# Gathering the leaves of a fifth tree, and forming three low parts on GpSimd

### What is the reference?

```python
h = tok(x); h = h + attn(layernorm(h)); h = h + ffn(layernorm(h))

def ffn(x):                                  # 4096 rows of 256
    logits = x @ W_in.T + b_in               # 8 trees x 255 nodes
    decisions = logits > 0
    acts = silu(logits)
    current = 0; dmap = one_hot(current)
    for d in range(7):
        moves = decisions[current]
        current = (current - (2**d - 1)) * 2 + moves + 2**(d + 1) - 1
        dmap = dmap + one_hot(current)
    return (acts * dmap) @ W_out.T
```

### What was edited?

Tree 5 joins `LEAVES`: its half 1 is no longer computed and its leaf rows are gathered, as for trees 1 to 4. The trees with both halves are now 0, 6 and 7. The low part of their half 1 is formed by GpSimd (`low_far`) in the order of the trees between the gathers, with a semaphore of its own, `far_lo`; in group 0 VectorE still forms it. ScalarE gets the leaf silu of tree 5 at the end of a group. The buffers are laid out again for a fifth set of gathered rows.

```diff
-LEAVES = (1, 2, 3, 4)
+LEAVES = (1, 2, 3, 4, 5)
+FARS = [p for p in range(PAR) if p not in LEAVES]
+        def far_tenant(g, p):
+            same = [q for q in FARS if q % 2 == p % 2]
+            n = same.index(p)
+            return (g, same[n - 1]) if n else (g - 1, same[-1])
...
+            def low_far(g, p):
+                pool.wait_ge(hi_ready, NT * g + tile(p, 1) + 1)
+                apart(pool, pool_waited)
+                need(pool, ffn_full, PAR * g + p - 1)
+                apart(pool, pool_waited)
+                nc.gpsimd.tensor_tensor(m_lo[p % 2][1][:], acts[p % 2][1][:], m_hi[p % 2][1][:].bitcast(F32),
+                                        ALU.subtract).then_inc(far_lo, 1)
+
             def gather_leaves(g, half, par):
                 if not first(g):
-                    for r in range(LT):
-                        gather_leaf(g, r)
+                    for p in range(PAR):
+                        if p in LEAVES:
+                            gather_leaf(g, rank(p))
+                        else:
+                            low_far(g, p)
             def last_tail(g, half, par):
...
                 gather_leaf(0, 3)
+                gather_leaf(0, 4)
                 add_rows(g, half, par)
...
             def silus(g, p):
...
-                    need(act, lo_ready, NT * old + tile(q, halves(q) - 1) + 1)
+                    if m == 0:
+                        need(act, lo_ready, PAR * old + q + 1)
+                    else:
+                        before, far = far_tenant(g, p)
+                        need(act, far_lo, FN * before + far_before(far) + 1)
...
             def trees(g, half, par, following):
...
+                for p in LEAVES:
+                    if p + 3 >= PAR:
+                        leaf_silu(g, p)
...
             def low(g, p):
-                for m in range(halves(p)):
-                    dve.wait_ge(hi_ready, NT * g + tile(p, m) + 1)
-                    need(dve, ffn_full, PAR * g + p - 1)
-                    nc.vector.tensor_tensor(m_lo[p % 2][m][:], acts[p % 2][m][:], m_hi[p % 2][m][:].bitcast(F32),
-                                            ALU.subtract).then_inc(lo_ready, 1)
+                dve.wait_ge(hi_ready, NT * g + tile(p, 0) + 1)
+                need(dve, ffn_full, PAR * g + p - 1)
+                nc.vector.tensor_tensor(m_lo[p % 2][0][:], acts[p % 2][0][:], m_hi[p % 2][0][:].bitcast(F32),
+                                        ALU.subtract).then_inc(lo_ready, 1)
+                if first(g) and p in FARS:
+                    dve.wait_ge(hi_ready, NT * g + tile(p, 1) + 1)
+                    nc.vector.tensor_tensor(m_lo[p % 2][1][:], acts[p % 2][1][:], m_hi[p % 2][1][:].bitcast(F32),
+                                            ALU.subtract).then_inc(far_lo, 1)
...
             def combine(g, p):
                 for m in range(halves(p)):
-                    pe.wait_ge(lo_ready, NT * g + tile(p, m) + 1)
+                    if m == 0:
+                        pe.wait_ge(lo_ready, PAR * g + p + 1)
+                    else:
+                        pe.wait_ge(far_lo, FN * g + far_before(p) + 1)
```

More of the change, by code:

```diff
@@ L42 @@
 WT = 2 * PAR
-LEAVES = (1, 2, 3, 4)
+LEAVES = (1, 2, 3, 4, 5)
 LT = len(LEAVES)
+TW = 2 * P + LT + LT % 2
 KEPT = [2 * p + m for p in range(PAR) for m in range(2) if m == 0 or p not in LEAVES]
 NT = len(KEPT)
+FARS = [p for p in range(PAR) if p not in LEAVES]
+FN = len(FARS)
 Q_PARTS = (0, 0, 1, 1, 0, 2)
@@ L377, in tile, with far_before @@
             return KEPT.index(2 * p + m)
+        def far_before(p):
+            return len([q for q in FARS if q < p])
+        def far_tenant(g, p):
+            same = [q for q in FARS if q % 2 == p % 2]
+            n = same.index(p)
+            return (g, same[n - 1]) if n else (g - 1, same[-1])
         def rank(p):
@@ L423, in tower_kernel @@
         x_hi1, x_lo1 = [sb3(f"x_{part}1", [P, CM, GT], F32R) for part in ("hi", "lo")]
+        sb3("gap_att_a", [P, XS * P - 2 * CM * NT * P - 2 * CM * GT])
         acts = [[sb3(f"acts{n}{m}", [P, GT]) for m in range(2)] for n in range(2)]
@@ L430, in tower_kernel @@
         m_lo = [[sb3(f"m_lo{n}{m}", [P, GT], F32R) for m in range(2)] for n in range(2)]
-        leaf_rows = [sb3(f"leaf_rows{r}", [P, TILES, LR]) for r in range(LT - 1)]
+        leaf_rows = [sb3(f"leaf_rows{r}", [P, TILES, LR]) for r in range(3)]
         dots = [sb3(f"dots{r}", [P, TILES]) for r in range(LT)]
@@ L434, in tower_kernel @@
         leaf_at = [sb3(f"leaf_at{r}", [P, TILES], mybir.dt.int32) for r in range(LT)]
-        used = 4 * GT + GT + 3 * TILES * C + 8 * GT + (LT - 1) * TILES * LR + 3 * LT * TILES
+        used = 4 * GT + GT + 3 * TILES * C + 8 * GT + 3 * TILES * LR + 3 * LT * TILES
         sb3("gap_att_b", [P, XS * 2 * P - used])
@@ L448, in tower_kernel @@
         xn3 = [xn3_0, xn3_1]
[L449 to L452, removed]
+        treef = sb3("treef", [P, TW])
+        tree = sb3("tree", [P, TW], BF16)
+        sb3("gap_ekp", [P, (T + P) // 2 + T // 2 + 3 * T // 2 - TW - TW // 2])
+        leaf_rows.append(sb3("leaf_rows3", [P, TILES, LR]))
         products = sb3("products", [P, TILES, C])
+        sb3("gap_rv", [P, T * HD + CM * C + C - TILES * LR - TILES * C])
+        leaf_rows.append(sb3("leaf_rows4", [P, TILES, LR]))
         stage3.close()
@@ L456, in tower_kernel @@
         wi_rounded, wo_rounded, wi_split, wo_split = (sem(n) for n in ("wi_rounded", "wo_rounded", "wi_split", "wo_split"))
-        x_rounded, hi_ready, lo_ready = (sem(n) for n in ("x_rounded", "hi_ready", "lo_ready"))
+        x_rounded, hi_ready, lo_ready, far_lo = (sem(n) for n in ("x_rounded", "hi_ready", "lo_ready", "far_lo"))
         h3_loaded, out_stored = two("h3_loaded"), two("out_stored")
@@ L1669, in tree_constants @@
     tree[P - 1] = -turns
-    steps = np.zeros((P, LT), np.float32)
+    steps = np.zeros((P, TW - 2 * P), np.float32)
     for r in range(LT):
```

### Where does the old version spend its time?

The page is one execution under the profiler, slowest core; times in us unless marked ns, Lnnn a source line. Parts: engine busy times, 40 slices in busy tenths (PEclk is TensorE's granted clock), DMA queues, the critical chain, the costliest instruction groups (busy, mean ns, idle before and its releaser), DMA issues.

```text
span 1067.0 us, 28497 instructions
## 1 busy us (share of the span) xinstructions
PE 960.4 (90%) x10976; PEld 844.0 (79%) x11008; DVE 746.0 (70%) x1516; ACT 662.9 (62%) x1768; POOL 312.5 (29%) x336
## 2 busy tenths in 40 slices
PE   2888889899898998989999989887989999999998
PEld 1776778789787897978988878886868788788787
DVE  3697966576474776655765648566868788888877
ACT  1365777767576676676766765575635755755744
POOL 6765100011021121212121221125334624524523
PEclk9999979999999999999999999888999999999999
DMA  6388693453552646446526426426434524524524
GB/s 192 100 244 252 195 244 109 84 96 101 141 87 69 164 82 138 96 86 132 108 80 152 90 77 155 142 47 132 122 104 144 165 84 144 167 82 141 153 79 140
DMA packets 105953, 136.62 MB, mean 128 GB/s; under 512 B 11608, under 2 KB 89840, under 8 KB 105712
## 3 DMA queue, kind: packets, MB, share of 16 engines
q0 software_dynamic: 20736, 63.21, 25.2%
q1 hardware_dynamic: 85104, 71.84, 24.0%
HBM read 97.18 MB, written 37.75 MB: 126 GB/s over the span
## 4 chain that ended last, share of the span: by engine, by line
PE 63%; DVE 13%; ACT 9%; issue 7%; DMA 4%; another core or an unknown queue 1%; POOL 1%; SPq 0%; DVEq 0%; ACTq 0%; POOLq 0%
PE ps L1622 10%; PE ps L1414 9%; PE ps L1473 8%; PE ps L1394 7%; PE ps L1601 7%; PE ps L1436 6%; PE ps L1453 4%; PE ps L1426 3%; ACT probs L822 3%; PE ps L1509 2%; DVE stats L215 2%; PE ps L1318 1%; DMA qk_d<-parts 1%; DVE m_lo L1201 1%
## 5 line engine op out<-in xcount | busy, mean ns | idle before, releaser
L822 ACT ACTIVATE probs<-ps,neg_max 128x128 f32<-128x128 f32 (+1 forms) x512 | 235.7, 521 | 38.9 <-DVE neg_max L1075 30.8
L1075 DVE TENSOR_REDUCE neg_max<-ps 128x2 f32<-128x512 f32 (+1 forms) x192 | 133.0, 693 | 120.6 <-PE ps L1426 119.6
L676 POOL DMA_INDIRECT leaf_rows<-leaf,leaf_at x128 | 130.4, 1019 | 166.5 <-DVE leaf_at L1215 131.6
L925 ACT ACTIVATE acts<-ps,small 128x512 f32<-128x512 f32 x96 | 65.4, 681 | 114.1 <-remote 69.0
L1394 PE MATMUL ps<-q_stack,r_stack 97*128 97x64 bf16 x1536 | 117.4, 234 | 18.5 <-DVE att_b L1087 8.6
L822 ACT ACTIVATION_READ_ACCUMULATOR probs<-ps,neg_max 128x1 f32 x512 | 126.7, 253 | 0.0
L1436 PE MATMUL ps<-ident,probs 128*128 128x128 f32 x768 | 122.3, 283 | 2.1 <-ACT probs L822 2.1
L1394 PEld LDWEIGHTS ps<-q_stack,r_stack 97*128 97x128 bf16 x1536 | 98.9, 113 | 26.5 <-ACT att_b L834 16.5
L1622 PE MATMUL ps<-wo_hi,m_hi 128*128 128x256 f32 x384 | 114.0, 297 | 1.5 <-DVE m_lo L1201 1.1
L1622 PE MATMUL ps<-wo_lo,m_hi 128*128 128x256 f32 x384 | 110.3, 287 | 0.0
L1622 PE MATMUL ps<-wo_hi,m_lo 128*128 128x256 f32 x384 | 110.1, 287 | 0.0
(11 more groups left out here) (135 smaller groups left out, 2124.7 us busy)
## 6 DMA issues: line engine op xcount, KB each, us to landing
qk_d<-parts SPq DMA_DIRECT2D x32, 384.0 KB, 3.5
q_stack<-qk_d SPq DMA_DIRECT2D x48, 256.0 KB, 5.6
k_stack<-qk_d SPq DMA_DIRECT2D x192, 64.0 KB, 2.8
k_stack<-qk_d SPq DMA_DIRECT2D x48, 128.0 KB, 4.7
h_d<-h_new SPq DMA_DIRECT2D x8, 512.0 KB, 3.4
v_d<-v_out SPq DMA_DIRECT2D x8, 512.0 KB, 5.0
v_in<-v_d SPq DMA_DIRECT2D x8, 512.0 KB, 5.3
y_d<-y1s POOLq DMA_DIRECT2D x32, 128.0 KB, 4.0
```

Source lines behind the costliest of these rows:

```text
L676: pool.indirect_dma_start(leaf_rows[r][:, i, :], None, leaf, off).then_inc(leaf_loaded[r], 16)
L822: ins = nc.scalar.activation(pr[:, cols], sc[:, cols], ACT.Exp, bias=neg_max[:, x:x + 1], accum_out=sums[par][:, x // XB, x % XB:x % XB + 1])
L1075: nc.vector.tensor_reduce(neg_max[:, s * XP[par]:(s + 1) * XP[par]], ps[:, 2 + s % 2, :].rearrange("p (x s) -> p x s", x=XP[par]), AX.X, A ...
```

### How fast was the old version?

| what | value |
|---|---|
| time, median of 3 (lowest, highest) | 1068.9 us (1065.83, 1071.8) |
| profiled execution, its span | 1068.85 us, 1067.0 us |
| mean granted TensorE clock | 0.966 |
| busy PE / DVE / ACT / POOL | 90% / 70% / 62% / 29% |
| 950 to 980 us (tree stage): PE / DVE / ACT / POOL busy | 28.83 / 25.12 / 21.01 / 16.35 us of 30 |
| chain that ended last: PE / DVE / ACT / POOL | 63% / 13% / 9% / 1% |

### What happened to the run time?

The kernel now needs 3.3% more time.

The changed kernel takes 1106.28 us in the median (1100.5 to 1109.21), beside 1068.12 us (1065.83 to 1071.8) for the kernel before in the same runs: ratio 1.0332, 95% interval 1.0288 to 1.0376. It is slower by 38 us, where about 10 were forecast, and lies above the range, which ended at 1088.

What follows compares the result with a forecast made beforehand. TensorE paced the kernel before; GpSimd would become the pace, adding 10 to 14 us over groups 1 to 7; group 0 saves about 3, the last finish comes about 1 later: net plus 8 to 12, likeliest 1079 us, range 1068 to 1088.

Steps and rivals of the forecast that it cites:

- TensorE sets the pace; half a tree less is 2.8 us a group: Tree stage, eight groups: TensorE paces each 40.0 us group; fewer logit and combine matmuls save about 2.8 us, 22 us over eight.
- VectorE's finish and the next decisions come some 0.5 us past need: End of a group: tree 5's late rows, dots, activation and add push VectorE's finish and next first decisions 0.5 us late.
- TensorE waits 4.3 us for tree 6's low part from GpSimd: Tree 6's combine: its low half, behind twenty gathers, comes at 981.3; TensorE waits from 977.0, adding 1.5 us per group net.
- Group 0 saves about 3 us: First group of the tree stage: low parts stay on VectorE, so it saves about 3 us.
- The faster rival: Gathers at 1.25 us with the low part hidden: TensorE keeps about 1 us a group, near 1059 us; chance of faster 0.12.

### Why was the prediction wrong?

The main cause first. The half tree taken off TensorE was worth almost nothing, because in the kernel before VectorE's ordered list of work was nearly as long as TensorE's, and both halves of the change lengthen that list. Over groups 1 to 7 the change lost 39.5 us: 30.6 for the leaf work of tree 5 (with five gathered trees and all low parts on VectorE, seven groups took 310.2 us, and 279.7 with this work left out on every engine), 10.9 for the low parts on GpSimd (321.1 against 310.2 us), less 1.9 for the half tree that TensorE no longer computes (281.6 against 279.7). That the 30.6 us are VectorE's is read from the traces, where every large wait of TensorE is for VectorE. No run isolates it: with only VectorE's dots and additions for tree 5 left out of the changed kernel, seven groups took 313.7 us, 7.4 less.

- **"TensorE sets the pace; half a tree less is 2.8 us a group": this step failed.** The sum of TensorE's instructions was nearly right, its worth was not. With the second half of tree 5 computed nowhere and gathered nowhere, TensorE was busy 2.3 us less in a group, yet the group took 39.6 us against 40.1, and the kernel 1065.4 against 1071.0 us, a ratio whose interval reaches 1.0002; TensorE's wait for VectorE's comparisons grew from 0.9 to 2.6 us. TensorE looked saturated (38.40 of 40.07 us busy, hardly a gap in the chain), and VectorE, busy 33.58 us, looked free. But VectorE spent most of the rest in waits of its own order: 2.7 us for ScalarE's high parts, 1.3 for the first reach, 1.2 for the first logits. The last two, and 0.5 us at `finish`, are waits for TensorE, so the two lists were close to a tie. How close, the run with tree 5's half left out says and not these sums: a group got 0.5 us shorter, and VectorE itself had been spared 0.7. In the changed kernel VectorE took 5.96 us from one comparison to the next (942.82 to 948.78: it compares, decides, copies the index, waits for ScalarE, subtracts, adds and takes dot products), where TensorE had 4.8 us of work (943.63 to 948.4) and waited 1.18. In a group TensorE waited 4.9 us for the comparisons.
- **"VectorE's finish and the next decisions come some 0.5 us past need": mis-sized, the term that counts most.** From the decision of tree 7 to the next group's first decision VectorE needed 15.6 us in place of 11.3. The dots (1.4 us), the wait for ScalarE (0.9) and the additions (1.7) for tree 5 all stand in it, and two stalls (2.7) besides; against them two subtractions (1.2) and about 1 us of waits are gone from it. The prediction laid this work beside the arrival of the rows; it had to be laid end to end with the rest of VectorE's list.
- **"TensorE waits 4.3 us for tree 6's low part from GpSimd": the arrival was right, the wait was not.** The low part was ready 27.3 us after the first gather (27.8 forecast). But TensorE, held by VectorE's comparisons, came there at the same moment (its second half of tree 6 began at 958.68, the low part ended at 958.62) and lost 0.2 us. With GpSimd's subtractions taken out the kernel still took 1095.8 us.
- **What the prediction left out: GpSimd's subtraction stops VectorE.** It gave the subtraction 1.28 us on GpSimd and no cost elsewhere. Two of three in a group meet a scaled addition or a dot product of VectorE, which read two operands from SBUF: 1.64 and 1.07 us longer. Subtractions between spare buffers, for whose result no other engine waits, made the kernel with all low parts on VectorE 19.5 us slower over seven groups (1120.2 against 1095.8 us in all). The changed kernel, where VectorE is spared three subtractions, took 8.6 us less than that one over seven groups, so the move cost more than it freed. The Trainium skill, "SBUF — State Buffer", section "Who interferes with whom", says that a VectorE instruction with two SBUF inputs contends with a GpSimd instruction that reads SBUF, and that the later of the two is blocked until the first is done. By that rule, the trace agrees: one of the four additions took 2.12 us in place of 0.48 beside a GpSimd subtraction of 1.31 us, and where a VectorE instruction was in front the GpSimd one took 1.51 in place of 1.31. VectorE's 1.64 us are more than the 1.31 that the profile gives GpSimd; what makes up the difference is not shown.
- **"Group 0 saves about 3 us": not seen.** Its finish came at 781.55 against 780.74. Over all profiled runs that point lies anywhere between 775.6 and 786.8, so one trace each can't judge 3 us there.
- **Direction right, for the wrong reasons; size wrong.** Slower was forecast at 0.74, by 8 to 12 us; it was 38. Most of the forecast loss was a wait for GpSimd's queue that cost 0.2 us, while the costs that came were put at 0.5 us or at nothing, so the right direction was partly luck. The faster rival, 1059 us with the gathers at their fast pace, had TensorE keeping what it was spared, and so rested on the same failed step.

One small cost may be inside these numbers. In the changed kernel ScalarE's 1.28 us table load before the silu of tree 2 starts only after VectorE's comparison, in the kernel before right after reach. With the wait for the comparison written last, the load again started right after reach and seven groups took 305.6 us in place of 310.2, 4.6 less, though the kernel's time (1096.7 against 1095.8 us) does not resolve it. The written order of these waits is the same in both kernels, so why the load moved stays open.

### What carries over to other kernels?

An engine that shows 96% busy need not be alone in setting the pace: add up the ordered list of the next one, its waits for other engines included. Work taken off the first is worth little when that list is nearly as long. Work that moves from the matmuls to gathered rows is paid on VectorE, so price it there, end to end. Before an elementwise operation goes to GpSimd, look at what VectorE runs beside it: here VectorE instructions with two operands in SBUF took 1.05 to 1.77 us longer beside a GpSimd subtraction of 1.3 us, and the move cost more than it freed.

### What did the hardware show that was not expected?

- A GpSimd subtraction of 128x512 lengthens a VectorE instruction of 128x256 with two SBUF operands from 0.42 us to 1.47 to 2.19 us, even when the buffers have nothing in common. VectorE's decision at 975.05, which reads PSUM, kept its 0.74 us beside the subtraction at 974.62.
- The order in which two waits are written before a silu moved ScalarE's 1.28 us table load: with the comparison last it started right after reach, otherwise after the comparison. It is no full rule, as in the kernel before the load started right after reach with the other order.
- GpSimd's gathers hold their pace beside all this: 20 of them took 25.95 us from the start of the first to the end of the last (931.35 to 957.30), 1.30 us each, as 16 did before.
